# Sums of squares for the q/k norm: five squares with a running sum on ScalarE, or one square on ScalarE and a reduction on VectorE

## The diff under test

ScalarE no longer makes five squares of 64 columns with an accumulated sum each; it makes one square of all 320 columns and no sum. VectorE makes the five sums with one reduction over `SQ`, ahead of its rotary work on the same tile, and this now counts up `sumsq`, on which GpSimd waits. The wait that keeps `SS` from being written too early moves with it from ScalarE to VectorE.

```diff
--- before.py
+++ after.py
@@ -590,12 +590,8 @@
                             act.wait_ge(s.proj_psum, past.proj_psum + p + 1)
                             if p >= 2:
                                 act.wait_ge(s.sumsq, past.sumsq + p - 1)
-                            if p >= 4:
-                                act.wait_ge(s.rstd_qk, past.rstd_qk + p // 2 - 1)
-                            for h in range(GH):
-                                last = act.activation(SQ[:, i, h, :], PS[:, bank, h * DH:(h + 1) * DH], ACT.Square,
-                                                      accum_out=SS[:, p % 4, h:h + 1])
-                            last.then_inc(s.sumsq, 1)
+                            act.activation(SQ[:, i, :, :],
+                                           PS[:, bank, 0:GH * DH].rearrange("p (h d) -> p h d", d=DH), ACT.Square)
                             g = p // NT
                             if plan.main:
                                 act.wait_ge(s.pv_psum, past.pv_psum + GU // 2 * (g + 1))
@@ -837,6 +833,9 @@
                             i, t = p % 2, p % NT
                             ps = PS[:, plan.bank("proj", p), 0:GH * DH]
                             dv.wait_ge(s.v_ready, past.v_ready + p + 1)
+                            if p >= 4:
+                                dv.wait_ge(s.rstd_qk, past.rstd_qk + p // 2 - 1)
+                            dv.tensor_reduce(SS[:, p % 4, :], SQ[:, i, :, :], AX.X, ALU.add).then_inc(s.sumsq, 1)
                             if p >= 1:
                                 dv.wait_ge(s.rope_parts, past.rope_parts + p)
                             if p >= 4:
```

## The program it belongs to

```python
def _rms_norm(x, w):
    var = jnp.mean(jnp.square(x), axis=-1, keepdims=True)
    return x * jax.lax.rsqrt(var + EPS) * w
...
q = (inputs @ Wq.T).reshape(b, l, H, DH)
k = (inputs @ Wk.T).reshape(b, l, KV, DH)
v = (inputs @ Wv.T).reshape(b, l, KV, DH)
q = _rms_norm(q, q_norm_w).transpose(0, 2, 1, 3)
k = _rms_norm(k, k_norm_w).transpose(0, 2, 1, 3)
```

## Where the time went without the edit

| | |
|---|---|
| median of 3 executions | 3734.76 us (3733.96 to 3739.32) |
| the profiled execution's own time | 3734.76 us |
| its span in the profile | 3732.3 us |
| granted TensorE clock, mean | 0.969 |
| TensorE busy (PE) | 3378.3 us, 91% |
| VectorE busy (DVE) | 2572.1 us, 69% |
| ScalarE busy (ACT) | 2277.3 us, 61% |
| GpSimd busy (POOL) | 977.5 us, 26% |
| chain that ended last | PE 60%, DVE 25%, issue 7%, ACT 7%, POOL 2% |

### Its profile

One profiled execution on the slowest core, in us unless ns is written; L12 is line 12 of the kernel. 1 busy time (PEld: TensorE's weight loads), 2 busy tenths in 40 slices (PEclk: granted clock), 3 DMA queues, 4 the chain that ended last, 5 costly groups with the idle time before them and its releaser, 6 DMA issues.

```text
span 3732.3 us, 81365 instructions
## 1 busy us (share of the span) xinstructions
PE 3378.3 (91%) x29449; PEld 2262.8 (61%) x29449; DVE 2572.1 (69%) x5677; ACT 2277.3 (61%) x7121; POOL 977.5 (26%) x1246
## 2 busy tenths in 40 slices
PE   6989899998989989998998999989899898999975
PEld 3556665665656666665665656656565665656644
DVE  6567776767776677676767777677676767767654
ACT  5667575665756656575665756657566565756622
POOL 4140503205050140503305041150502305042010
PEclk8999999999999999999999999999999999999976
DMA  2000000000000000000000000000000000000000
GB/s 69 16 15 2 29 5 24 10 9 25 2 24 10 21 13 2 30 4 24 10 8 26 2 24 10 16 18 2 24 10 24 10 5 29 2 24 7 13 15 4
DMA packets 53336, 57.49 MB, mean 15 GB/s; under 512 B 8848, under 2 KB 35280, under 8 KB 52944
## 3 DMA queue, kind: packets, MB, share of 16 engines
q1 hardware_dynamic: 52944, 52.30, 4.7%
HBM read 47.56 MB, written 4.72 MB: 14 GB/s over the span
## 4 chain that ended last, share of the span: by engine, by line
PE 60%; DVE 25%; issue 7%; ACT 7%; POOL 2%; DMA 0%; SPq 0%; DVEq 0%; ACTq 0%; POOLq 0%
PE PS L1081 12%; PE PS L1088 10%; PE PS L1106 9%; PE PS L1255 4%; PE PS L1229 4%; DVE NMX L824 4%; PE PS L1240 3%; PE PS L1138 2%; DVE ATT L844 2%; ACT SQ L596 2%; PE PS L1175 2%; DVE ATT L846 2%; ACT ATT L561 2%; PE PS L1293 2%; DVE KP L313 2%
## 5 line engine op out<-in xcount | busy, mean ns | idle before, releaser
L561 ACT ACTIVATE ATT<-PS,NMX 128x512 f32<-128x512 f32 x1024 | 694.9, 683 | 523.9 <-DVE NMX L824 522.1
L824 DVE TENSOR_REDUCE NMX<-PS 128x1 f32<-128x512 f32 x1024 | 650.5, 677 | 371.2 <-PE PS L1081 371.1
L1088 PEld LDWEIGHTS PS<-ID,ATT 128*128 128x128 f32 x4096 | 440.6, 141 | 379.6 <-issue 379.6
L1081 PE MATMUL PS<-QKT 64*128 64x512 f32 x2048 | 591.9, 653 | 74.8 <-ACT ATT L561 63.1
L491 POOL COPY GSIL<-REC 128x512 f32<-128x512 f32 x128 | 78.8, 615 | 1848.9 <-DVE REC L821 1848.9
L1088 PE MATMUL PS<-ID,ATT 128*128 128x128 f32 x4096 | 561.0, 280 | 0.0
L1106 PE MATMUL PS<-ATT,VE 128*64 128x128 f32 x8192 | 554.7, 277 | 3.3 <-DVE CXT L816 3.3
L1106 PEld LDWEIGHTS PS<-ATT,VE 128*64 128x64 f32 x8192 | 438.8, 137 | 59.0 <-issue 55.4
L569 ACT ACTIVATE ATT<-PS 128x512 f32<-128x512 f32 x768 | 428.8, 598 | 0.0
L596 ACT ACTIVATE SQ<-PS 128x64 f32<-128x64 f32 x1280 | 268.9, 235 | 147.5 <-PE PS L1138 147.5
L649 ACT ACTIVATE WATT<-WATT 128x512 f32<-128x512 f32 x256 | 161.6, 631 | 245.0 <-DVE WATT L937 153.2
(11 more groups left out here) (189 smaller groups left out, 5718.1 us busy)
## 6 DMA issues: line engine op xcount, KB each, us to landing
X<-in_x SPq DMA_DIRECT2D x32, 256.0 KB, 3.0
X<-weights SPq DMA_DIRECT2D x64, 128.0 KB, 2.9
XN<-weights SPq DMA_DIRECT2D x64, 128.0 KB, 2.9
GSIL<-weights SPq DMA_DIRECT2D x64, 128.0 KB, 2.9
R<-weights SPq DMA_DIRECT2D x64, 128.0 KB, 2.9
out<-X1B SPq DMA_DIRECT2D x16, 256.0 KB, 2.4
WQKV<-in_wqkv SPq DMA_DIRECT2D x1, 768.0 KB, 6.9
WG<-in_wg_t SPq DMA_DIRECT2D x1, 576.0 KB, 4.8
```

The source lines that it names most:

```text
L561: act.activation(PR[:, u % NP, :], PS[:, plan.bank("scores", u), :], ACT.Exp, bias=NMX[:, u:u + 1], accum_out=SUM[:, u:u + 1]).then_inc(s. ...
L824: dv.tensor_reduce(NMX[:, u:u + 1], PS[:, plan.bank("scores", u), :], AX.X, ALU.max, negate=True).then_inc(s.neg_max, 1)
L1081: pe.matmul(PS[:, banks[half], :], QKT[rows, g, j % 2, t * P:(t + 1) * P], QKT[rows, g, 2, :], start=True, stop=True).then_inc(s.s_psum, 1)
L1088: last = pe.transpose(PS[:, bank, k * P:(k + 1) * P], PR[:, v % NP, k * P:(k + 1) * P], ID[:, :])
```

## Forecast, written ahead of the run

VectorE was taken to set the pace in each stretch's second half, waiting for ScalarE in the first. Loss 54 less gain 26 gives 28 us, taken as 33 with GpSimd slowing: 3768 us, range 3738 to 3796.

## Timing with the edit

Run time went up by 0.96%.

The kernel takes 3772.87 us (median of 4, 3771.94 to 3773.8) against 3736.45 us before (median of 4, 3733.96 to 3739.32): 36.4 us more, a ratio of 1.0096 with a 95% interval from 1.0082 to 1.0111.

A forecast was written before the change was run, and what follows sets the result against it.

The forecast's parts named there:

- Saturated late tiles: About nine tiles in each of 14 passes, VectorE saturated: each reduction adds its full 0.43 us, 54 us in all.
- freed time of ScalarE: In the saturated tiles of 14 passes, ScalarE's saved time was claimed to be worth nothing.
- quantisation product: Second half of a projection stretch: VectorE's quantisation instruction ending at 1793.23 us, rotary work following at 1793.27, shown as back-to-back work.
- Early tiles: About four tiles a pass where VectorE waited for ScalarE: path shorter by 0.7 - 0.43 = 0.3 us each.
- The first two passes: Without quantisation, nearly all their tiles were taken to wait for ScalarE and gain: 32 x 0.3 us.
- A little more where the reduction and GpSimd slow each other: VectorE's reduction and GpSimd's work were to slow each other, raising the loss from 28 to 33 us.
- The way to the other side: VectorE's wait for ScalarE shrinks in most tiles and late reductions fall into gaps: about 3715 us; faster by over 0.2%, chance 0.12.
- the loop through the PSUM bank: VectorE's wait for ScalarE as a loop through that bank, giving back its 0.7 us for most of the tiles.

## Afterwards

### Why the prediction was right in its sum, and where its steps missed

The forecast was 3768 us, 33 us more than before; the kernel took 3772.9 us, 36.4 us more.

**Main cause.** A stretch is the run of 16 projection tiles, 0 to 15, in one pass; in passes 2 to 15 VectorE has quantisation to do beside it. VectorE sets the pace of the last ten tiles of a stretch (it was idle there for 3.0 of 32.34 us), and the change lengthens these tiles, while it shortens those before them: from tile 5 to tile 15 a pass took 32.34 us before and 36.31 after, 0.40 us a tile, 14 x 3.97 = 55.6 us in all. With the change made only in tiles 0 to 5 the kernel took 3692.6 us, 44 us less than before; with the whole change it took 3772.9. With the square on ScalarE alone, and no reduction, it took 3667.2 us. So the reduction costs 105.7 us in all (64 in the last ten tiles, 15 in the first five, 25 between the stretches) and the shorter work on ScalarE gives back 69.

**Saturated late tiles: nine of them, 0.43 us each, 54 us in 14 passes.** The place is right; the size, ten tiles at 0.40 us, 55.6 us, came out by luck. The reduction lasts 485 ns and the next instruction starts 0.40 us after it, so a pass has 4.04 us of reductions in these tiles. But VectorE's idle time there fell from 3.04 to 1.66 us, so the reduction did not add its full length; and its rotary additions, which meet GpSimd's multiplications (below), grew from 4.75 to 6.17 us. The two errors, 1.4 us each, cancel. In other kernels they do not: with an extra reduction in the kernel before, in the same place, the ten tiles lost 2.25 us a pass, and with the reduction behind the rotary work 2.13. The freed time of ScalarE was said to be worth nothing there; with the reduction left out those ten tiles took 31.74 us against 32.34, so it was worth 0.6 us a pass. (The "quantisation product" of the forecast is the step that adds or subtracts; nothing hangs on the name.)

**Early tiles gain 0.3 us each, four a pass.** Right in sum: 1.50 us from tile 0 to tile 5 where 1.2 was forecast. The square was put at 0.42 us and takes 0.438. It is not 0.3 us a tile, though: two of the five steps from tile to tile gained 0.64 and 0.68 us, one 0.20 and two nothing, and 0.57 of the 1.50 us are shorter rotary additions. The 0.3 us is seen at tile 0, where the work from the start of the square to the cosine multiplication took 1.28 us before and 0.99 after.

**The first two passes gain 9.6 us.** Wrong: they lose 1.8 us. The step that failed is that a pass without quantisation on VectorE was taken to wait for ScalarE at every tile. GpSimd sets the pace there. In pass 0 the chain of waits goes through its power function, once for two tiles, every 4.9 us (start us, us):

```profile
20.03 1.97 POOL RS L459
...
24.91 2.08 POOL RS L459
...
29.89 2.13 POOL RS L459
```

Its scalings take 2.2 us more for two tiles; of the chain from 15 to 60 us of the kernel before, the power function and the scalings make 54%. In pass 1 GpSimd, the last of the five times with a count, is the busiest engine of the stretch, 40.96 of 46.90 us:

```profile
178.10:225.00 46.90, 40.19 (x185) 24.11 (x184) 28.56 (x56) 30.67 (x188) 40.96 (x51) 1.00 0.12 35
```

What ScalarE saves is of no use there: even with no reduction at all these two stretches took 33.39 and 46.55 us against 33.76 and 46.85. With the reduction the sums come later, and behind the rotary work, later still, pass 0 grew to 38.28 us. There late sums at GpSimd do cost.

**A little more where the reduction and GpSimd slow each other (5 us).** The mechanism was misplaced. The reduction is never slowed:

```profile
L838 DVE TENSOR_REDUCE SS<-SQ x256: 472/486/490, 18.0 to 3410.7; 128x5 f32<-128x320 f32 x128
```

Its minimum, median and maximum over 256 are 472, 486 and 490 ns. What is slowed is an instruction with two inputs in SBUF. The rotary addition, in the same columns:

```profile
L851 DVE TENSOR_TENSOR ATT<-ATT x256: 491/494/1567, 19.4 to 3412.1; 128x320 f32<-128x320 f32 x128
```

It goes from 491 to 1567 ns, and the 1.56 us case begins right behind a GpSimd multiplication; all 91 that lasted over 550 ns ran beside one. In the last ten tiles these additions grew by 1.42 us a pass, 20 us in 14 passes, which is part of the 55.6 us and not beside it. The Trainium skill (SBUF — State Buffer, "Who interferes with whom") says that a VectorE instruction with two SBUF inputs contends with a GpSimd instruction that reads SBUF, and that a `tensor_reduce` never does on this chip; the trace agrees with both where GpSimd multiplies, while the 93 additions beside only its power function over 10 columns took 491 to 494 ns.

**Not in the prediction: TensorE's clock.** Behind the last tile TensorE waits for the quantised values, 3.29 us after against 2.27 before in one pass. In the records of after, the granted clock then falls to 0.50, 1.2 GHz, for about 7 us in seven of passes 2 to 14 and for 3.5 us in the six others; before, it falls there for 3.5 us in twelve of them and not in one. Within a kernel with an extra reduction the next tile 0 came 173.59 us after the last one without such a fall, 174.95 with the short one and 175.99 with the long one. At these prices, 1.4 and 2.4 us, the falls cost 16 us before and 25 after, an estimate of 9 us more. Measured from tile 15 to the start of the next tile 0's square, these parts grew by 0.64 us a pass, 8.3 us; the 0.3 us that tile 0 gains takes 3.8 us of it back, and 4.6 us are left. The Trainium skill (TensorE: Matmul & The Clock Gate, "Part 1: The HAM clock gate") says that the engine's clock depends on how busy it has lately been, and that the cold state is 1.2 GHz; this case shows the fall behind idle time, but also the same 3.44 us of idle time without a fall.

**The sum.** The late loss of 55.6 us, the early gain of 21.0, 1.8 in passes 0 and 1 and 4.6 between the stretches (the clock less tile 0's gain) give 41.0 us, against 40.9 between the profiles and 36.4 between the medians. Against the forecast of 33 us the first two passes are 11.4 us worse, the part between the stretches 4.6 and the late tiles 1.6; the early tiles are 4.2 us better, and the 5 us set down for GpSimd are not there as a term of their own. The side and the place of the loss were right; that the sum came so near is luck in part, as the errors above nearly cancel.

**The way to the other side.** It was said that with the late reductions in gaps, and the loop through the PSUM bank giving back its time, the kernel would take about 3715 us. This hangs on where the reduction stands. Ahead of the rotary work it cost; behind it the kernel took 3723.4 us, 49 us less than after, with the same instructions. Per pass that is 2.1 us inside the stretch and 1.9 us between stretches. Inside, VectorE's idle time is the same (2.98 and 2.73 us) and what shrinks is the additions (8.94 to 8.17 us) and the quantisation (11.53 to 9.84), that is, how often they meet GpSimd. Between, it is the clock: TensorE was idle 1.21 us for GpSimd and 0.58 us for the quantised values instead of 3.29, and its clock did not fall there in any pass from 2 to 14. So position costs as much as the net loss of the change. Why the other order meets GpSimd less often was read from single rows and not tried on its own.

### What to carry to other kernels

Before work is moved to a less busy engine, look at who is saturated in the stretch where it runs, not at the page's shares: VectorE had 69% over the span, and in the last ten tiles of a stretch, 32 us, only 3 us of idle time. A first price is the spacing of the instructions (0.40 us), times the saturated tiles; but the same ten reductions cost 2.1, 2.25 or 3.97 us a pass by where they stood and what ran beside them, so the engine that runs beside it, here GpSimd, has to be looked at too. The gain on the other engine counts only where it is waited for; a split by tile kept the gain without the loss (3692.6 us). And the order on the busy engine is worth a try: the same reduction behind the rotary work was worth 49 us. Little of that came from freeing the PSUM bank sooner, as the first five tiles gained 0.3 us a pass by it; most was less contention and a clock that did not fall.

### What was not expected of the hardware

A reduction of 320 columns in SBUF costs as much as an elementwise operation of that size that reads PSUM: 485 ns against 481. An addition of that size with two inputs in SBUF takes 0.49 us or up to 1.57, by what GpSimd is doing. And a wait of TensorE costs more than its length: with its clock at 1.2 GHz behind it, the 12 transposes and four score matmuls that followed took 2.82 and 2.08 us instead of 1.53 and 1.13, and the next pass began 2.4 us later than in another pass of the same kernel with the same wait, where the clock stayed at 2.4 GHz.
